# First attention in four groups of heads, its second output behind the first gate products

**Profile.** The page is one execution under the profiler, slowest core; times in us unless marked ns, Lnnn a source line. Parts: engine busy times, 40 slices in busy tenths (PEclk is TensorE's granted clock), DMA queues, the critical chain, the costliest instruction groups (busy, mean ns, idle before and its releaser), DMA issues.

```text
span 586.1 us, 9313 instructions
## 1 busy us (share of the span) xinstructions
PE 549.0 (94%) x3700; PEld 428.5 (73%) x3700; DVE 316.6 (54%) x474; ACT 211.0 (36%) x338; POOL 338.2 (58%) x326
## 2 busy tenths in 40 slices
PE   7877999999999999999999997999995889999996
PEld 5643454688888888888888885888884678888884
DVE  1899726572445454321004678888996355444066
ACT  0774776232222222220000105777887243333000
POOL 8694001105978757657589685456565249977611
PEclk9997999999999999999999998999998999999999
DMA  8332000002554441211113222422231003322112
GB/s 246 145 88 54 1 3 1 1 2 93 178 177 126 163 160 54 55 55 54 48 61 103 59 91 66 98 55 58 55 82 32 0 20 108 90 73 72 55 54 89
DMA packets 24459, 44.28 MB, mean 76 GB/s; under 512 B 2656, under 2 KB 5088, under 8 KB 24416
## 3 DMA queue, kind: packets, MB, share of 16 engines
q1 hardware_dynamic: 19904, 34.63, 20.4%
q10 hardware_dynamic: 4512, 9.04, 4.6%
HBM read 37.38 MB, written 2.10 MB: 67 GB/s over the span
## 4 chain that ended last, share of the span: by engine, by line
PE 64%; issue 13%; POOL 11%; DVE 5%; ACT 4%; DMA 1%; SPq 0%; POOLq 0%; DVEq 0%
PE banks L504 20%; PE banks L506 19%; PE banks L508 14%; PE banks L597 3%; DVE smax L1123 3%; PE banks L582 2%; POOL z L380 2%; POOL ring L493 2%; POOL vs L387 2%; POOL cT L378 2%; POOL rstd L362 1%; POOL ring L489 1%; PE banks L520 1%; PE banks L632 1%; DMA b_qkv<-bqkv 1%
## 5 line engine op out<-in xcount | busy, mean ns | idle before, releaser
L504 PE MATMUL banks<-xh,ring 128*128 128x512 f32 x400 | 158.1, 395 | 3.7 <-issue 3.7
L506 PE MATMUL banks<-xl,ring 128*128 128x512 f32 x400 | 157.1, 393 | 1.8 <-issue 1.8
L493 POOL TENSOR_TENSOR ring<-raw,ring 128x512 fp32r<-128x512 f32 x75 | 99.6, 1328 | 5.9
L504 PEld LDWEIGHTS banks<-xh,ring 128*128 128x128 f32 x400 | 75.9, 190 | 21.9 <-issue 6.1
L506 PEld LDWEIGHTS banks<-xl,ring 128*128 128x128 f32 x400 | 75.9, 190 | 16.0 <-issue 0.2
L508 PE MATMUL banks<-xh,ring 128*128 128x512 f32 x224 | 87.2, 389 | 0.0
L362 POOL TENSOR_TENSOR rstd<-mv,half 128x1 f32<-128x1 f32 x32 | 19.3, 605 | 103.2 <-DVE mv L1204 102.3
L489 POOL TENSOR_TENSOR ring<-raw,uscale 128x512 fp32r<-128x512 f32 x42 | 45.0, 1071 | 56.9 <-PE banks L508 51.3
L504 PE MATMUL banks<-ring,hid 128*128 128x512 f32 x184 | 71.8, 390 | 0.0
L508 PE MATMUL banks<-ring,hid 128*128 128x512 f32 x184 | 71.6, 389 | 0.0
L948 ACT CAST hid<-hf 128x512 fp32r<-128x512 f32 x46 | 28.5, 620 | 107.9 <-DVE hf L1228 71.1
(11 more groups left out here) (138 smaller groups left out, 917.6 us busy)
## 6 DMA issues: line engine op xcount, KB each, us to landing
raw<-units SPq DMA_DIRECT2D x87, 256.0 KB, 2.6
scan<-units ACTq DMA_DIRECT2D x8, 1024.0 KB, 5.6
kbd<-kT SPq DMA_DIRECT2D x32, 128.0 KB, 2.3
x_tok<-x SPq DMA_DIRECT2D x1, 2048.0 KB, 10.7
out<-x_tok SPq DMA_DIRECT2D x8, 256.0 KB, 2.0
xT<-xT SPq DMA_DIRECT2D x4, 256.0 KB, 5.3
xT<-xT SPq DMA_DIRECT2D x1, 1024.0 KB, 8.8
bias<-b SPq DMA_DIRECT2D x1, 768.0 KB, 3.9
```

What stands on the lines that cost most here:

```text
L493: nc.gpsimd.tensor_tensor(lo, w, hi.bitcast(F32), ALU.subtract).then_inc(w_ready, 1)
L504: nc.tensor.matmul(psum, sh, mh, start=first, stop=False)
L506: mm = nc.tensor.matmul(psum, sh, ml, start=False, stop=last and sl is None)
```

**Timings so far.**

| quantity | value |
|---|---|
| median of 3 runs | 588.12 us |
| profiled execution: its own time | 588.17 us |
| profiled execution: span, mean granted clock | 586.1 us, 0.983 |
| PE busy | 549.0 us (94%) |
| PE weight load busy | 428.5 us (73%) |
| DVE busy | 316.6 us (54%) |
| ACT busy | 211.0 us (36%) |
| POOL busy | 338.2 us (58%) |
| chain that ended last | PE 64%, issue 13%, POOL 11%, DVE 5%, ACT 4% |

**Reference program.**

```python
qk = (x @ Wqk_w.T + Wqk_b).reshape(b, n, H, E, 2)
q, k = qk[..., 0], qk[..., 1]
v = (x @ Wv_w.T + Wv_b).reshape(b, n, H, E)
scores = jnp.einsum('bhqd,bhkd->bhqk', q, k)
attn = jax.nn.softmax(scores, axis=-1) / HEAD_DIM ** 0.5
out = jnp.einsum('bhsl,bhlv->bhsv', attn, v)
x = _layernorm(x + out @ Wo_w.T + Wo_b)
...
g, u = linear_dsv3(xf, w1, w1_scale), linear_dsv3(xf, w3, w3_scale)
y = linear_dsv3(silu(g) * u, w2, w2_scale)
x = _layernorm(x + y)
```

**Modification.**

- The maxima, their split and their turn go in four groups (a batch's heads 0 to 3, then 4 to 7) instead of two batches. The transposed scores of a group run while the maxima of the next group are taken, two per step; the first two products of the next group stand ahead of the turn of the group's own maxima.
- The stacks of batch 1 are turned in the steps of groups 0 and 1; GpSimd, not ScalarE, writes their sources, and VectorE evacuates five of the 16 stacks (before: one). All eight turns of the maxima go through bank 7 and ScalarE.
- QT and KT are read in 96 rows instead of 128, and the four fills of the rows above fall out. Each split in three has four operations instead of five.
- The way out of batch 0 moves by some steps. Of batch 1, the turn to features and the four products with Wo go in between the first two pairs of gate and up products.
- The biases are loaded on ScalarE's queue, the input of batch 1 in two pieces, and the projections of tiles 6 and 7 come after the first stacks.

```diff
-STACK_ON_VECTOR = 1
+STACKS_ON_VECTOR = (1, 9, 11, 13, 15)
+STACK_STEP = {(0, 1): 8, (0, 3): 9, (1, 0): 10, (1, 2): 11, (2, 1): 12, (2, 3): 13, (3, 0): 14, (3, 2): 15}
+GROUPS = 4
...
+        def next_maxima(step):
+            return range(2 + 2 * step, 4 + 2 * step) if step < 7 else range(0)
...
-            for a in (QT[0], KT[0], QT[1]):
-                step(ms(a[STACK:P, :, :].bitcast(F32), 0.0))
-            ms(KT[1][STACK:P, :, :].bitcast(F32), 0.0).then_inc(pool_init, 1)
...
+            for a in range(PARTS):
+                ins = nc.gpsimd.tensor_copy(place(Qst[1][:, :, :, 0:ROWS], a, 0), spread(a, 0))
+            ins.then_inc(pool_stack, 1)
+            pool.wait_ge(pe_T, 7)
+            for a in range(PARTS):
+                ins = nc.gpsimd.tensor_copy(place(Kst[:, :, :, 0:ROWS], a, 1), spread(a, 1))
+            ins.then_inc(pool_stack, 1)
...
+            transpose_stack(0)
+            transpose_stack(1)
+            project0(6)
+            scores_for_max(0, range(2))
+            project0(7)
+            for m in range(2, 16):
+                scores_for_max(0, range(m, m + 1))
+                if m % 2 == 1 and m < 14:
+                    transpose_stack(2 + m // 2 - 1)
...
+            for group in range(GROUPS):
+                if group < GROUPS - 1:
+                    scores_for_max(group + 1, range(2))
+                transpose_max(group, 0)
+                if group:
+                    weigh_values(2 * group - 1, 0)
+                    weigh_values(2 * group - 1, 1)
+                for i in range(8):
+                    u = 2 * group + i // 4
+                    scores_transposed(u, i % 4)
+                    if i == 0:
+                        transpose_max(group, 1)
+                    if group < GROUPS - 1:
+                        scores_for_max(group + 1, next_maxima(i))
+                    if i < 2 and group:
+                        weigh_values(u - 1, 2 + i)
+                    if i >= 4:
+                        weigh_values(u - 1, i - 4)
+                    if (u, i % 4) in STACK_STEP:
+                        transpose_stack(STACK_STEP[u, i % 4])
+                    outputs(u, i % 4)
             for kt in range(TB):
                 weigh_values(7, kt)
-            output_to_tokens(1)
-            transpose_x(0, 2, 0)
-            transpose_x(0, 3, 1)
-            output_to_features(1)
-            for t in range(TB, TILES):
-                output_product(t)
-
-            gate_up(0, 0)
-            gate_up(0, 1)
+            transpose_x(0, 3, 7)
+            output_to_tokens(1, 0)
+            output_to_tokens(1, 1)
+
+            gate_up(0, 0, True, lambda: output_to_features(1))
+            output_product(4)
+            output_product(5)
+            gate_up(0, 1, True, lambda: output_product(6))
+            output_product(7)
```

More of the change, by code:

```diff
@@ L183, in build @@
                ("wqkv", "bqkv", "eye", "x", "wo", "uscale", "fscale", "bias1")}
-        got_xT = [sem(f"got_xT{t}") for t in range(TB + 1)]
+        got_xT = [sem(f"got_xT{t}") for t in range(TB + 2)]
         raw_in = [sem(f"raw_in{i}") for i in range(RAW)]
@@ L213, in build @@
         act_T = sem("act_T")
-        act_W, dve_W = sem("act_W"), sem("dve_W")
+        act_W = sem("act_W")
         act_exp = sem("act_exp")
@@ L264, in stack_read, with stack_bank @@
         def stack_read(n):
[L266 to L274, removed]
+            if n in STACKS_ON_VECTOR:
+                return dve_T, STACKS_ON_VECTOR.index(n) + 1
+            return act_T, n + 1 - sum(v < n for v in STACKS_ON_VECTOR)
+        def stack_bank(n):
+            return 2 + n % 6 if n < 8 else 7
+        def next_maxima(step):
+            return range(2 + 2 * step, 4 + 2 * step) if step < 7 else range(0)
         def place(rows, a, qk):
@@ L322, in _ @@
                 sp.dma_start(xT0[:, :, cols], xT[0][:, :, cols]).then_inc(got_xT[t], 16)
-            sp.dma_start(b_qkv[:], bqkv.partition_broadcast(P)).then_inc(got["bqkv"], 16)
-            sp.dma_start(xT0[:, :, N:], xT[1]).then_inc(got_xT[TB], 16)
+            for i in range(2):
+                cols = slice(i * 256, (i + 1) * 256)
+                sp.dma_start(xT0[:, :, N + i * 256:N + (i + 1) * 256], xT[1][:, :, cols]).then_inc(got_xT[TB + i], 16)
+            sp.dma_start(ident16[:], eye16).then_inc(got["eye"], 16)
             sp.dma_start(ident[:], eye).then_inc(got["eye"], 16)
-            sp.dma_start(ident16[:], eye16).then_inc(got["eye"], 16)
             sp.dma_start(uscale[:], unit_scale.partition_broadcast(P)).then_inc(got["uscale"], 16)
@@ L514, in project0 @@
                     pe.wait_ge(got["wqkv"], 16)
-                if t <= TB:
-                    pe.wait_ge(got_xT[t], 16)
+                if t <= TB or t == TB + 2:
+                    pe.wait_ge(got_xT[t if t <= TB else TB + 1], 16)
                 if t in (2, 3):
@@ L522, in project0, with transpose_stack @@
                 mm.then_inc(pe_qkv0, 1)
-            def transpose_stack(b, i, hh):
-                n = 8 * b + i
-                if n == 0 and hh == 0:
+            def transpose_stack(n):
+                b, i = divmod(n, 8)
+                if n == 0:
                     pe.wait_ge(got["eye"], 32)
-                if i < 2 and hh == 0:
-                    pe.wait_ge(dve_stack if n == 0 else act_stack, b + 1)
-                if 2 <= n < 6 and hh == 0:
+                if n == 0:
+                    pe.wait_ge(dve_stack, 1)
+                elif n == 1:
+                    pe.wait_ge(dve_stack, 2)
+                    pe.wait_ge(act_stack, 1)
+                elif n == 8:
+                    pe.wait_ge(pool_stack, 2)
+                if 2 <= n < 6:
@@ L533, in transpose_stack @@
                     pe.wait_ge(dve_qkv0, n + 3)
-                if n >= 6 and hh == 0:
+                if n in (6, 7):
                     pe.wait_ge(*stack_read(n - 6))
+                if n in (8, 12):
+                    pe.wait_ge(act_W, n // 2 - 2)
+                elif n > 8:
+                    pe.wait_ge(*stack_read(n - 1))
                 src = (Kst, Qst[b])[i % 2]
[L537 to L551, removed]
+                for hh in range(2):
+                    for t in range(TB):
+                        c = hh * N + t * P
+                        mm = nc.tensor.transpose(bank16(stack_bank(n))[0:STACK, c:c + P],
+                                                 src[:, t, 2 * (i // 2) + hh, :], ident16[:])
@@ L552, in scores_for_max @@
+                mm.then_inc(pe_T, 1)
+            def scores_for_max(group, products):
+                b = group // 2
+                for m in products:
+                    n = 16 * group + m
+                    h, t = divmod(n % 32, TB)
+                    if m % (2 * TB) == 0:
                         pe.wait_ge(*stack_read(8 * b + h))
@@ L555, in scores_for_max, with transpose_max @@
                         pe.wait_ge(dve_max, n - 1)
-                    nc.tensor.matmul(bank[n % 2], QT[b][:, h, t * P:(t + 1) * P], KT[b][:, h, :],
+                    nc.tensor.matmul(bank[n % 2], QT[b][0:STACK, h, t * P:(t + 1) * P], KT[b][0:STACK, h, :],
                                      start=True, stop=True).then_inc(pe_S, 1)
[L560 to L565, removed]
+            def transpose_max(group, i):
+                b, g = divmod(group, 2)
+                if i == 0:
+                    pe.wait_ge(dve_mparts, group + 1)
+                    if group == 0:
+                        pe.wait_ge(*stack_read(5))
+                    elif group == 3:
+                        pe.wait_ge(act_oT, 1)
+                    else:
+                        pe.wait_ge(*stack_read(4 * group + 7))
+                else:
+                    pe.wait_ge(act_W, 2 * group + 1)
                 for hh in range(2):
@@ L576, in scores_transposed @@
                 n = 4 * u + i
-                if n % 2 == 0 and half == 0:
-                    pe.wait_ge((act_W, dve_W)[b], (4 * g + i) // 2 + 1)
+                if n == 0:
+                    for k in range(2, 8):
+                        pe.wait_ge(*stack_read(k))
+                if i % 2 == 0 and half == 0:
+                    pe.wait_ge(act_W, u + i // 2 + 1)
                 if n >= 2:
@@ L583, in scores_transposed @@
                         banks[1 + n % 2][:, kt // 2, (kt % 2) * 256:(kt % 2) * 256 + 256],
-                        KT[b][:, 4 * g + i, kt * P:(kt + 1) * P],
-                        QT[b][:, 4 * g + i, half * 256:(half + 1) * 256], start=True, stop=True)
+                        KT[b][0:STACK, 4 * g + i, kt * P:(kt + 1) * P],
+                        QT[b][0:STACK, 4 * g + i, half * 256:(half + 1) * 256], start=True, stop=True)
                 mm.then_inc(pe_ST, 1)
@@ L593, in weigh_values @@
                     pe.wait_ge(pool_v, b + 1)
-                    if u >= 2:
-                        pe.wait_ge(*output_read(u - 2))
+                    if u:
+                        pe.wait_ge(act_OT, u)
```

(260 more changed lines are left out.)

29 lines of the change are left out of this document (13 added, 16 removed).

**Estimate beforehand.** Only the first 111 us could change, paced by the maxima up to about 60 us, then TensorE. Of about 18 us recoverable, 15 are lost again: 3 us gained, perhaps half a microsecond at the start, giving 584.6 us, range 578.5 to 590.

**After the run.** Change in run time: +0.76%.

The changed kernel took 593.85 us (median of 6 runs, 591.82 to 597.64); the kernel before took 589.80 us beside it. The ratio is 1.0076, with a 95% interval of 1.0046 to 1.0106: slower by some 4 us, where 3.5 us less had been forecast.

A forecast was written before the change was run, and what follows sets the result against it.

The forecast's parts named there:

- The way out: Batch 1's four products with Wo, moved behind the first gate: VectorE finishes layernorms 4 and 5 first, perhaps 1 us given back.
- the size of the split: First split of the maxima: 4.7 us before, estimated at 2.2 us with half the columns and one operation fewer.
- The second step: Three later borders between groups of maxima: each waits for its own split, partly hidden, about 1.6 us, 5 us together.
- The overlap: Attention: 48 of 64 maxima overlap the exponentials, before about half; better overlap could recover about 18 us, 3 us gained.
- The start: Start of the kernel: the biases come sooner, perhaps half a microsecond gained.
- some 15 of 18 us: Attention: of about 18 us recoverable, about 15 lost again to group 0's maxima, first split, first steps, later borders and layernorms.
- The slow side: Attention groups: three engines' 13 to 16 us in fixed order, borders 4 to 5 us each, about 595 us; slower 0.06.

**Why the prediction was wrong.**

**The main cause.** Ahead of each group's transposed scores, VectorE splits the group's maxima into bf16 parts ("the split", four small operations), and TensorE waits for it before it turns them. Two of the four splits run while GpSimd splits weights, and they take 3.7 and 4.0 us, where the other two take 0.9 us each. With GpSimd's first eight weight units in two batches that miss all four splits, and nothing else changed, the changed kernel took 586.92 us instead of 593.85. The last product of probabilities and values ("the last weighing") started at 100.41 instead of 106.11 us.

**Where the 5.3 us come from.** The profiled executions compare at two points, the last weighing, which ends the attention, and the second double turn of the input (TensorE's transposes of two more tiles) between the gate products. "Clear" means that GpSimd's weight work was moved so that it meets no split.

| kernel | last weighing, us | second double turn, us | between, us |
|---|---|---|---|
| before | 101.98 | 128.70 | 26.72 |
| before, splits clear of GpSimd | 99.71 | 126.43 | 26.72 |
| after | 106.11 | 134.03 | 27.92 |
| after, splits clear of GpSimd | 100.41 | 128.27 | 27.86 |

The collision costs the changed kernel 5.70 us (106.11 less 100.41) and the kernel before 2.27 us (101.98 less 99.71): 3.43 us more. The order in four groups, clear of it, is 0.70 us slower than the old one. The way out is 1.20 us slower. Together 5.33 us. These are single executions, and even their starts differ: the first reduction comes at 21.55, 21.20, 21.01 and 21.08 us, in the order of the table. Counted from it, the collision costs 5.77 and 1.92 us, and the clear new order is 0.82 us slower. So the large term is sure and the two small ones are not, though the timed runs agree with their sign, as the two clear kernels are 1.7 us apart by their medians (586.92 and 585.23 us; the 95% intervals of their ratios to the kernel before, 0.9937 to 0.9998 and 0.9907 to 0.9961, overlap). The clear old order even ran 30 to 40 us at a granted clock of 0.68, where the kernel before had 1.00, and its first split started 1.2 us later; so its 2.27 us may understate what the collision costs there. What lowered that clock is open.

**The step that failed** is the size of the split. The prediction took the old split of 4.7 us, and halved it to 2.2 us because it has half the columns and one operation fewer; the new split took 3.7 us. The 4.7 us were no cost of columns: they were five operations, of which the last four each ended 0.07 to 0.10 us after a GpSimd instruction of 1.0 to 1.3 us had ended. VectorE's timeline of the kernel before, with one operation of the second split for comparison, and GpSimd's:

```profile
42.17 0.93 DVE L1135 TENSOR_TENSOR srest<-smax,Qst 128x32 f32<-128x32 f32 x1
43.13 1.34 DVE L1136 CAST Qst<-srest 128x32 bf16<-128x32 f32 x1
44.51 0.93 DVE L1137 TENSOR_TENSOR srest<-srest,Qst 128x32 f32<-128x32 f32 x1
45.47 0.99 DVE L1138 CAST Qst<-srest 128x32 bf16<-128x32 f32 x1
...
70.17 0.25 DVE L1136 CAST Qst<-srest 128x32 bf16<-128x32 f32 x1
```

```profile
41.99 1.04 POOL L491 TENSOR_TENSOR raw<-raw,uscale 128x512 f32<-128x512 f32 x1
43.11 1.26 POOL L493 TENSOR_TENSOR ring<-raw,ring 128x512 fp32r<-128x512 f32 x1
44.33 1.04 POOL L489 TENSOR_TENSOR ring<-raw,uscale 128x512 fp32r<-128x512 f32 x1
45.33 1.04 POOL L491 TENSOR_TENSOR raw<-raw,uscale 128x512 f32<-128x512 f32 x1
```

The old kernel's second split, of the same shape and with GpSimd idle, took 1.3 us in the same trace, so the ratio of the two was there to be read. The three operations that collide took 0.95 to 1.35 us each with 16 columns, and the four took 0.93 to 1.34 us each with 32: half the columns saved nothing.

**The second step** was to give the three later borders (the points where a group's split, turn and evacuation stand ahead of its transposed scores) 1.6 us each, partly hidden. The first of these took a split of 4.0 us, for which TensorE waited 3.2 us; the other two, with GpSimd idle, were cheaper than forecast, with 0.2 to 1.0 us of waits around the turn. The prediction looked at which engine does how much in a group, and not at which GpSimd work now falls on which border. Smaller groups make more splits, and the weights' eight units, 27 us of GpSimd, cover two of four.

**What held.** The overlap did shorten TensorE's waits for the maxima, 7.7 us down to 1.4, but by less than this seems. Of the 7.7 us that the prediction read as waits for the maxima, 5.0 us were one wait across the first split, put down to the reduction behind it. TensorE's timeline of the kernel before:

```profile
47.25 1.21 PE L556 MATMUL banks<-KT,QT 128*128 128x512 bf16 x2 [5.01 <-DVE smax L1123]
```

In the changed kernel TensorE waits for the splits by name, 6.5 us. With both orders clear of GpSimd the waits for the maxima are 4.5 us in the old and 1.6 us in the new. The start was half a microsecond earlier (first reduction at 21.01 instead of 21.55 us), but this is within the scatter of single executions: 19.65 to 21.20 us in five of the new start, 21.20 to 21.55 us in three of the old. With the collision removed, the changed kernel takes 2.4 us less than the kernel before beside it (586.92 and 589.36 us), near the forecast 3.5. But that is not the overlap's gain: the old order, cleared in the same way, is as fast or faster (585.23 us). In the clear new order the splits and the evacuations of the turned maxima cost TensorE 2.6 us of waits that the old order does not have, about what the overlap saves (4.5 less 1.6 us). The estimate that some 15 of 18 us would be lost again at borders was, if anything, too kind.

**The way out** was said to cost perhaps 1 us, as VectorE finishes layernorms 4 and 5 ahead of its first hidden product. It does: TensorE waits 1.4 us for the first hidden product and 0.6 us for the second. Net of what the interleaving gives, the segment is 1.2 us longer. With the way out put back ahead of the gate products the kernel took 594.28 us, so its place was not the cause.

**The slow side** that the prediction named, 595 us from dearer borders, was right in its time, but by luck. Its reason, three engines with 13 to 16 us of fixed work in a group, did not hold: two borders were dear, and they became cheap when GpSimd alone was moved.

**What to carry to other kernels.**

A chain of small dependent VectorE operations on the critical path must be costed by what GpSimd does at that moment, not by its columns: look for the same operation at another place of the trace, and if it is several times faster there, find GpSimd's instruction over it. Holding GpSimd back helps in full only if all such chains are cleared: held until the second split, the weights met the third, and more than 5.7 us of expected gain shrank to 1.3 us by the medians. Before a phase is cut into more groups, count the serial steps at each border; here four clear borders gave back about all that the overlap of 48 maxima had won (2.6 us of new waits against 2.9 us saved).

**What the hardware showed that was not expected.**

VectorE's operations of 0.18 to 0.24 us took 0.94 to 1.35 us under GpSimd's tensor operations, in the first split each ending 0.06 to 0.11 us after a GpSimd instruction had ended. The reductions out of the accumulation banks were untouched: 685 ns in the mean with GpSimd busy (40 to 50 us) and idle (60 to 82 us). The Trainium skill, page "SBUF — State Buffer", section "SBUF: two separate sides", says that VectorE and GpSimd share a pair of ports by an exclusive lock, held for the whole instruction, so that "the other fully blocks"; on VectorE's side this holds for operations in a two-port mode, or with two inputs in SBUF while GpSimd's operation reads SBUF. The trace agrees, with 0.24 us against 1.34 us for the same operation with two such inputs. What the trace adds is that a chain of dependent operations pays this at each link: by the end of one link GpSimd's next instruction has started (at 32.75 and 33.87 us, where the links end at 32.85 and 33.87 us).

The stretch from 50 to 60 us ran at a mean granted clock of 0.83 in the changed kernel, after TensorE had waited 3.2 us for the second split, and at 1.00 with the splits clear. Behind the first border the clock was 0.72 (30 to 40 us) with the collision and without it, although the wait for the split fell from 3.4 to 0.7 us. There a full microsecond for four score products of 256 columns (0.54 us at the full clock of 2.4 GHz) stayed in both, so clearing the split did not buy back that part.
